# A decoder layer on eight cores: the context's keys computed once and put into rows by twelve DMAs, five fill matmuls, new orders of work

**Trace summary.** The page is one execution under the profiler, slowest core; times in us unless marked ns, Lnnn a source line. Parts: engine busy times, 40 slices in busy tenths (PEclk is TensorE's granted clock), DMA queues, the critical chain, the costliest instruction groups (busy, mean ns, idle before and its releaser), DMA issues.

```text
span 83.3 us, 2086 instructions; the slowest of 8 cores (82.3 to 83.3 us)
## 1 busy us (share of the span) xinstructions
PE 73.7 (89%) x723; PEld 48.9 (59%) x723; DVE 59.3 (71%) x132; ACT 47.9 (58%) x114; POOL 31.8 (38%) x80
## 2 busy tenths in 40 slices
PE   4999997999998895869999799999999999999900
PEld 1315765754455363444565365655788999999800
DVE  5932697788699519999696977996106989785750
ACT  1405460668755776129587787888984813886200
POOL 7894758781503634777604664002000020002020
PEclk9999999999999999999999999999999999999997
DMA  0978100043311000021521200000000000000001
GB/s 5 267 150 295 58 1 1 1 126 140 122 71 57 1 0 12 0 89 47 126 86 50 97 30 0 1 1 8 1 0 8 0 0 0 0 0 26 14 0 32
DMA packets 3017, 4.00 MB, mean 48 GB/s; under 512 B 928, under 2 KB 1440, under 8 KB 3008
## 3 DMA queue, kind: packets, MB, share of 16 engines
q1 hardware_dynamic: 2816, 3.79, 16.3%
q10 hardware_dynamic: 192, 0.08, 0.4%
HBM read 3.71 MB, written 0.13 MB: 46 GB/s over the span
## 4 chain that ended last, share of the span: by engine, by line
issue 35%; PE 32%; DVE 17%; POOL 6%; DMA 3%; ACT 2%; POOLq 1%; SPq 0%
DVE neg_max L1055 10%; PE ps_key L441 6%; PE ps_score L402 5%; PE ps_score L426 4%; PE ps_u L463 3%; POOL q_spread L324 3%; DMA q_spread<-max_rows 3%; POOL rstd L295 3%; PE ps_x L484 2%; PE ps_score L411 2%; DVE q_cross L1031 1%; DVE q_own L1023 1%; PE ps_x L498 1%; DVE max_rows L1050 1%; PE ps_u L484 1%
## 5 line engine op out<-in xcount | busy, mean ns | idle before, releaser
L1055 DVE TENSOR_REDUCE neg_max<-ps_score 128x4 fp32r<-128x2048 f32 (+2 forms) x16 | 26.0, 1624 | 4.3 <-PE ps_score L426 4.3
L808 ACT ACTIVATE probs<-ps_key 128x512 f32<-128x512 f32 x44 | 24.5, 596 | 4.8 <-PE ps_key L441 3.9
L295 POOL TENSOR_TENSOR rstd<-var_eps,minus_half 128x1 f32<-128x1 f32 x6 | 3.3, 552 | 27.8 <-DVE var_eps L1077 27.7
L441 PE MATMUL ps_key<-q_spread,k_cross 128*128 128x512 f32 x32 | 12.7, 462 | 0.8 <-DMA q_spread<-max_rows 0.8
L324 POOL TENSOR_SCALAR q_spread<-q_cross 32x128 fp32r<-32x128 f32 x32 | 9.3, 291 | 7.0 <-issue 3.6
L344 POOL TENSOR_SCALAR_AFFINE_SELECT probs<-probs 128x512 f32<-128x512 f32 x8 | 5.8, 728 | 9.7 <-ACT probs L808 9.6
L463 PE MATMUL ps_u<-probs,v_cross 128*32 128x128 f32 x256 | 9.2, 277 | 0.0
L579 PE MATMUL ps_score<-x2T,w 128*128 128x128 f32 x64 | 8.7, 276 | 0.0
L441 PEld LDWEIGHTS ps_key<-q_spread,k_cross 128*128 128x128 f32 x32 | 5.5, 191 | 4.5 <-ACT probs L808 1.8
L579 PEld LDWEIGHTS ps_score<-x2T,w 128*128 128x128 f32 x64 | 8.0, 193 | 0.1
L463 PEld LDWEIGHTS ps_u<-probs,v_cross 128*32 128x32 f32 x256 | 6.3, 110 | 2.6 <-issue 1.5
(11 more groups left out here) (122 smaller groups left out, 116.3 us busy)
## 6 DMA issues: line engine op xcount, KB each, us to landing
w<-w_dram SPq DMA_DIRECT2D x8, 256.0 KB, 3.6
cross_pack<-cross_pack_dram SPq DMA_DIRECT2D x1, 384.0 KB, 6.6
x_pack<-x_pack_dram SPq DMA_DIRECT2D x1, 256.0 KB, 3.6
ctxT_in<-ctx_dram SPq DMA_DIRECT2D x1, 256.0 KB, 4.8
w_k_cross<-w_k_cross_dram SPq DMA_DIRECT2D x1, 256.0 KB, 6.0
q_spread<-max_rows SPq DMA_DIRECT2D x16, 2.0 KB, 1.6
tok_pack<-tok_pack_dram SPq DMA_DIRECT2D x1, 196.0 KB, 6.6
x_pack<-x_pack_dram SPq DMA_DIRECT2D x1, 144.0 KB, 3.1
```

Of the source, the lines that this page charges most:

```text
L441: mm(ps_key[:, KEY_BANK[s], :], (k_cross if u.cross else k_own)[:, u.j, u.order[c] * P:(u.order[c] + 1) * P], q_spread[:, u.t, u.j, :], st ...
L808: nc.scalar.activation(probs[:, s % PROB_BUFS, :], ps_key[:, KEY_BANK[s], :], ACT.Exp, scale=SCALE)\
L1055: v.tensor_reduce(out=neg_max[:, u.n, 0:ROW:MAX_STEP], in_=ps_score[:, :, 0:u.keys], axis=AX.X, op=ALU.max, negate=True).then_inc(max_read, 1)
```

**Old kernel.**

| what | before |
|---|---|
| time, median of 2 | 85.6 us (85.41 and 85.8) |
| the profiled execution: time, span | 85.18 us, 83.3 us |
| spans of the 8 cores | 82.3 to 83.3 us |
| PE busy | 73.7 us, 89% |
| DVE busy | 59.3 us, 71% |
| ACT busy | 47.9 us, 58% |
| POOL (GpSimd) busy | 31.8 us, 38% |
| granted PE clock, mean of each core | 0.972 to 0.995 |
| cross_keys L484 on the chain that ended last | ps_x 2%, ps_u 1% of the span |
| neg_max L1055 (the maxima), x16 | 26.0 us busy, mean 1624 ns |

**Reference program.**

```python
def _layernorm(x, axis=-1, eps=1e-05):
    m = jnp.mean(x, axis=axis, keepdims=True)
    v = jnp.var(x, axis=axis, keepdims=True)
    return (x - m) / jnp.sqrt(v + eps)
...
    def _L0_attn_ref(x, W_DKV, W_UK, W_UV, W_UQ, W_O):
        ...   # 16 heads of 8; keys and values from a latent of 32; causal softmax
        c_kv = x @ W_DKV
        k = (c_kv @ W_UK).reshape(b, t, h, hd)
        v = (c_kv @ W_UV).reshape(b, t, h, hd)
        q = (x @ W_UQ).reshape(b, t, h, hd)
...
    def _L0_xattn_ref(query, kv_source, w_q, w_k, w_v, w_o):
        q = (query @ w_q.T).reshape(B, T_q, N_HEADS, HEAD_DIM)
        k = (kv_source @ w_k.T).reshape(B, T_kv, N_HEADS, HEAD_DIM)
        v = (kv_source @ w_v.T).reshape(B, T_kv, N_HEADS, HEAD_DIM)
        scale = HEAD_DIM ** (-0.5)
        attn = jax.nn.softmax(jnp.einsum('bqhd,bkhd->bhqk', q, k) * scale, axis=-1)
        out = jnp.einsum('bhqk,bkhd->bqhd', attn, v).reshape(B, T_q, D_MODEL)
        return out @ w_o.T
...
    def _L0_ffn_ref(x, Wg, W1, W2):
        probs = jax.nn.softmax(jnp.einsum('btd,de->bte', x, Wg), axis=-1)
        top_w, top_i = jax.lax.top_k(probs, TOP_K)
        top_w = top_w / (jnp.sum(top_w, axis=-1, keepdims=True) + 1e-08)
        ...
        h = jnp.square(jax.nn.relu(jnp.einsum('td,edh->teh', xt, W1)))
        y = jnp.einsum('teh,ehd->ted', h, W2)
        out = jnp.einsum('te,ted->td', combine, y)
...
    x = _layernorm(x + _L0_attn_ref(x, ...), axis=-1)
    x = _layernorm(x + _L0_xattn_ref(x, ctx_1024, ...), axis=-1)
    x = _layernorm(x + _L0_ffn_ref(x, ...), axis=-1)
```

**Change tried.** The context's keys are now one product for all heads: ACT gathers the 128 columns of the weights that are not repeated (gather_w_k), PE makes one product into ps_u, ACT rounds it (kc_hi), and DVE subtracts (kc_low). Twelve DMAs of the SP queue then copy 32 rows each of kc_hi or kc_low to every fourth row of k_cross, one for each of 3 parts and 4 groups, two after each of the maxima's moves of units 1 to 6; a thirteenth fills the rows of ones. Rows of a cross head are thus ordered by dimension and then part, where they were ordered by part and then dimension; GpSimd reorders the columns of the query weights to match (order_w_q), DVE builds the column of factors for the queries' low parts, and the row of the maximum moves from 24 to 27. The loads of w1 follow units 6 to 9 instead of 2 to 5, those of w2 units 10 to 13 instead of 8 to 11. Five matmuls on zeros (fill) stand on PE between turn_ctx(1) and project_out(1). The orders on PE, ACT and DVE are changed in all three stages; the parts of the order not shown are moves of whole steps by a few places.

```diff
-ROW_LOW_K, ROW_LOW_Q, ROW_MAX = HD, 2 * HD, 3 * HD
+PARTS = ROW // HD
+ROW_LOW_K, ROW_LOW_Q, ROW_MAX = HD, 2 * HD, 3 * HD + PARTS - 1
+PART_LOW_Q, PART_ONE = 2, 3
 
...
-W1_AFTER, W2_AFTER = UNITS[2:6], UNITS[OWN_UNITS:OWN_UNITS + 4]
+KEYS_AFTER = UNITS[1:7]
+KEY_MOVES = [(j, part) for j in range(NG) for part in range(3)]
+W1_AFTER, W2_AFTER = UNITS[6:10], UNITS[10:14]
 W1_PIECE, W2_PIECE = E * HID // len(W1_AFTER), E // len(W2_AFTER)
...
-        kc_hi = sb("kc_hi", [P, 2, TC], F32R)
+        kc_hi, kc_low = sb("kc_hi", [P, TC], F32R), sb("kc_low", [P, TC], F32R)
+        w_k_once, w_q_by_part = sb("w_k_once", [P, P]), sb("w_q_by_part", [P, NG * P])
+        ones = sb("ones", [P // PARTS, TC])
+        low_turn, low_q_cross = sb("low_turn", [P, ROW]), sb("low_q_cross", [P, ROW])
...
+            sp.wait_ge(cross_set, 1)
+            sp.dma_start(k_cross[PART_ONE:P:PARTS, :, :].bitcast(F32),
+                         ones[:, None, :].broadcast_to([P // PARTS, NG, TC])).then_inc(kc_moved, 16)
...
+                for j, part in KEY_MOVES[u.n * 2 - 2:u.n * 2] if u in KEYS_AFTER else ():
+                    sp.wait_ge(kc_split, 1)
+                    source = kc_low if part == 1 else kc_hi
+                    sp.dma_start(k_cross[part:P:PARTS, j, :].bitcast(F32),
+                                 source[ROW * j:ROW * j + ROW, :].bitcast(F32)).then_inc(kc_moved, 16)
                 if u in W1_AFTER:
...
+            def order_w_q():
+
+                nonlocal whole
+                pool.wait_ge(cross_in, 16)
+                after_spreads()
+                by_part = w_q_cross.rearrange("p (h s d) -> p h d s", h=H, s=PARTS)
+                pool.tensor_scalar(w_q_by_part[:, :].rearrange("p (h d s) -> p h d s", h=H, s=PARTS), by_part, 1.0, 0.0,
+                                   ALU.mult, ALU.add).then_inc(w_q_ordered, 1)
+                whole = w_q_ordered, 1
...
+            order_w_q()
...
+            def fill(u, n):
+
+                pe.wait_ge(u_read, u.n)
+                for _ in range(n):
+                    mm(ps_u[:, P:], idle[:, 0:P], idle[:, P:], start=True, stop=True)
+
...
-            def cross_keys(j):
+            def cross_keys():
 
                 pe.wait_ge(ctx_in, 16)
-                pe.wait_ge(wk_in, 16)
-                if ps_context[j] is ps_x:
-                    claim_x((kc_stacked, j + 1))
-                elif j == 0:
-                    pe.wait_ge(q_stacked, 2)
-                else:
-                    pe.wait_ge(kc_stacked, j)
-                mm(ps_context[j][:, :], w_k_cross[:, j * P:(j + 1) * P], ctxT_in[:, :], start=True, stop=True)\
-                    .then_inc(kc_full, 1)
+                pe.wait_ge(q_stacked, 2)
+                pe.wait_ge(w_k_gathered, 1)
+                mm(ps_u[:, :], w_k_once[:, :], ctxT_in[:, :], start=True, stop=True).then_inc(kc_full, 1)
 
             def own_values():
...
-                    last = mm(out[:, (j - j0) * P:(j - j0 + 1) * P], w_q_cross[:, j * P:(j + 1) * P],
+                    last = mm(out[:, (j - j0) * P:(j - j0 + 1) * P], w_q_by_part[:, j * P:(j + 1) * P],
...
             project_k(0)
+            project_k(1)
             project_q(1)
             put_mask(own[0])
-            project_k(1)
             scores_by_query(own[0])
             project_q(2)
             put_mask(own[1])
             project_k(2)
             scores_by_query(own[1])
-            cross_keys(0)
+            cross_keys()
             put_mask(own[2])
             scores_by_query(own[2])
             own_values()
@@ -622,44 +648,41 @@
             put_mask(own[3])
             scores_by_query(own[3])
             cross_values()
-            scores_by_key(own[1], 0)
             put_mask(own[4])
             scores_by_query(own[4])
-            cross_keys(1)
-            cross_keys(2)
+            scores_by_key(own[1], 0)
+            values(own[0], 0)
             scores_by_key(own[2], 0)
             put_mask(own[5])
             scores_by_query(own[5])
-            values(own[0], 0)
+            values(own[1], 0)
+            turn_outputs(own[0])
             scores_by_key(own[3], 0)
-            cross_keys(3)
-            values(own[1], 0)
+            values(own[2], 0)
             put_mask(own[6])
             scores_by_query(own[6])
-            values(own[2], 0)
             scores_by_key(own[4], 0)
             values(own[3], 0)
-            turn_outputs(own[0])
+            scores_by_key(own[4], 1)
             turn_outputs(own[1])
             turn_outputs(own[2])
             turn_outputs(own[3])
             put_mask(own[7])
             scores_by_query(own[7])
+            scores_by_key(own[5], 0)
             turn_ctx(0)
-            scores_by_key(own[4], 1)
-            scores_by_key(own[5], 0)
             project_out(0)
+            scores_by_key(own[5], 1)
             values(own[4], 0)
             values(own[4], 1)
-            scores_by_key(own[5], 1)
             scores_by_key(own[6], 0)
+            scores_by_key(own[6], 1)
             values(own[5], 0)
             values(own[5], 1)
             turn_x(0)
-            scores_by_key(own[6], 1)
-            scores_by_key(own[7], 0)
             project_q_cross(0, 0)
             project_q_cross(0, 1)
+            scores_by_key(own[7], 0)
             scores_by_key(own[7], 1)
             scores_by_query(cross[0])
             values(own[6], 0)
@@ -672,6 +695,9 @@
             turn_outputs(own[7])
             scores_by_query(cross[1])
             turn_ctx(1)
+            fill(cross[0], 1)
+            fill(cross[0], 2)
+            fill(cross[0], 2)
             project_out(1)
             scores_by_key(cross[0], 0)
             scores_by_key(cross[0], 1)
...
             values(cross[0], 3)
             scores_by_key(cross[1], 0)
             scores_by_key(cross[1], 1)
+            turn_x(1)
             scores_by_query(cross[3])
-            turn_x(1)
             scores_by_key(cross[1], 2)
+            project_q_cross(1, 0)
             scores_by_key(cross[1], 3)
-            project_q_cross(1, 0)
             values(cross[1], 0)
             values(cross[1], 1)
             values(cross[1], 2)
+            values(cross[1], 3)
             scores_by_key(cross[2], 0)
             scores_by_key(cross[2], 1)
             scores_by_query(cross[4])
             scores_by_key(cross[2], 2)
+            project_q_cross(1, 1)
             scores_by_key(cross[2], 3)
-            project_q_cross(1, 1)
-            scores_by_key(cross[3], 0)
-            scores_by_key(cross[3], 1)
-            values(cross[1], 3)
-            scores_by_query(cross[5])
-            scores_by_key(cross[3], 2)
-            scores_by_key(cross[3], 3)
             values(cross[2], 0)
             values(cross[2], 1)
             values(cross[2], 2)
+            scores_by_key(cross[3], 0)
+            scores_by_key(cross[3], 1)
+            scores_by_query(cross[5])
             values(cross[2], 3)
+            scores_by_key(cross[3], 2)
+            scores_by_key(cross[3], 3)
+            turn_outputs(cross[0])
...
-            def round_cross_k(j):
-                act.wait_ge(kc_full, j + 1)
-                if j >= 2:
-                    act.wait_ge(kc_stacked, j - 1)
-                nc.scalar.activation(kc_hi[:, j % 2, :], ps_context[j][:, :], ACT.Identity, bias=one_k).then_inc(kc_rounded, 1)
+            def gather_w_k():
+                act.wait_ge(wk_in, 16)
+                copy(w_k_once[:, :].rearrange("p (h d) -> p h d", d=HD),
+                     w_k_cross[:, :].rearrange("p (h r) -> p h r", r=ROW)[:, :, 0:HD]).then_inc(w_k_gathered, 1)
+
+            def round_cross_k():
+                act.wait_ge(kc_full, 1)
+                copy(kc_hi[:, :], ps_u[:, :]).then_inc(kc_rounded, 1)
...
+                dve.wait_ge(cross_set, 4)
+                v.scalar_tensor_tensor(q_cross[:, j0:j1, rows], q_hi[:, j0:j1, rows].bitcast(F32), low_q_cross[:, 0:1],
                                        ps_q_cross[t][half][:, 0:(j1 - j0) * P].rearrange("p (j q) -> p j q", q=P),
                                        op0=ALU.mult, op1=ALU.add).then_inc(q_stacked, 1)
 
-            def stack_cross_k(j):
-
-                dve.wait_ge(kc_rounded, j + 1)
-                v.scalar_tensor_tensor(k_cross[:, j, :], kc_hi[:, j % 2, :].bitcast(F32), low_k, ps_context[j][:, :],
-                                       op0=ALU.mult, op1=ALU.add).then_inc(kc_stacked, 1)
+            def split_cross_k():
+
+                dve.wait_ge(kc_rounded, 1)
+                v.tensor_tensor(kc_low[:, :], ps_u[:, :], kc_hi[:, :].bitcast(F32), ALU.subtract).then_inc(kc_split, 1)
 
...
+            v.memset(ones[:, :], 1.0).then_inc(cross_set, 1)
+            v.memset(low_turn[:, :], 0.0).then_inc(cross_set, 1)
+            dve.wait_ge(cross_set, 2)
+            v.memset(low_turn[:, PART_LOW_Q:ROW:PARTS], -1.0).then_inc(cross_set, 1)
+            dve.wait_ge(cross_set, 3)
```

(140 more changed lines are left out.)

**Outcome.** The edit cost 5.0% of the run time.

The changed kernel took 90.23 us (median of 11, 89.5 to 91.21); the kernel before took 85.93 us on the same chip (median of 10). The ratio is 1.0505, 95% interval 1.0458 to 1.0552: 5% slower.

A forecast was written before the change was run, and what follows sets the result against it. It took PE's almost gapless chain of waits (about 14 to 25 us), then a nearly full PE, as the bound. Sum: 85.6 - 2.3 + 0.5 + 0.2 - 0.3 = 83.7 us, range 82.2 to 85.5 us.

The forecast's parts named there:

- Work taken off PE and DVE: Before the first cross unit: three key products (2.84 us) leave PE, some 2.2 us leaves DVE; counted as 2.3 us gained.
- The cost of the SP queue: Units 1 to 6: two key moves add about 1.1 us each; unit 3's maxima a bit late, 0.5 us off the gain.
- The strongest way to the other side: Key moves delay maxima's moves and land late: 2 us lost in own units, 1 us after, 86.7 us; slower had 0.08.
- Late key rows at the first cross unit: In the slower case, the last key moves land after the cross queries are ready, losing 1 us at the first cross unit.
- The five fills of the change: Fill matmuls on PE, at most 2.2 us in all, mostly falling in PE's waits; counted as 0.2 us lost.
- the new orders in the later stages: From the cross units to the end, new orders close a few gaps on nearly full PE; put at 0.3 us gained.

**Why the prediction was wrong.**

The forecast was 83.7 us (82.2 to 85.5), faster; measured were 90.23 us, slower, where the kernel before took 85.93 us.

**The main cause.** Twelve copies of the context's keys, issued on the SP queue (SyncE's) at about 0.6 us each, made the small DMAs behind them late, those that bring each unit's maxima to q_spread. PE then waited 1.35 us for one of them on core 0 (1.35 to 1.89 us on the eight cores), and the granted TensorE clock fell from 1.00 to 0.50 for 13 us. With eight matmuls on zeros put into that one wait, and nothing else changed, the clock stayed at 1.00 and the time was 85.95 us: the half clock cost 4.3 us. With the same copies issued by ScalarE in place of SyncE, without those matmuls, the time was 83.83 us: the queue's lateness cost the other 2.1 us (85.95 - 83.83; both ran beside the same runs of the kernel before, ratios 0.9986 and 0.9724).

**Work taken off PE and DVE, put at 2.3 us ahead of the first cross unit: the work went, but that stretch got only 1.0 us shorter.** Three context products and most of four stacking steps were to leave the path. With the copies issued by ScalarE, where the clock holds, PE was busy 70.5 to 71.9 us on the eight cores in place of 73.2 to 73.9 us, and DVE 57.7 us in place of 59.3 us (1.6 us less, where 2.2 us were forecast). But from PE's first product for the context's values to the first cross scores it took 15.1 to 15.3 us, in place of 16.2 us. PE waited for other steps instead, on core 0 for 0.39 us for masked probabilities and for 0.48 us for a transposed copy. The whole time fell all the same by 2.0 us against the kernel before beside it (83.83 and 85.84 us; ratio 0.9724, 0.9627 to 0.9821), as the stages behind the first cross scores were 0.7 us shorter too, and the start 0.4 us, which is no more than cores differ by there. So a saving was there and was hidden; that it comes near the forecast is in part luck.

**The cost of the SP queue, put at 0.5 us: the term that was mis-sized.** The cost of a pair of copies was read rightly from the queue's rows: about 1.1 us forecast, 1.23 us measured (one pair took 1.66 us). The mistake was to compare the queue's 1.6 us a unit with unit 3 alone and to stop there: PE started unit 3's product by key at 20.01 us after a wait of 0.23 us, near the 20.5 us of the forecast. But a unit took 1.9 us of the queue, unit 2's move, the first behind the copies, already went out 1.9 us after its maxima were ready, because the first pair waited for the subtraction, and unit 4's move 2.1 us after; it landed 2.6 us after its issue began (2.6 to 3.1 us on the eight cores), where the median landing is 1.7 us. The lateness was worth 2.1 us at full clock, four times the forecast. The traces split it: with the same load moved back, the late issues alone made the stretch to the first cross scores 1.1 us longer on the mean, and on five of eight cores PE waited a further 0.61 to 0.99 us for unit 7's move, which stood right behind a 256 KB load of w1 on the queue. The forecast had no term for that load, though the change had moved it there.

**The clock, not in the sum at all: the step that failed.** The forecast took a wait of PE to cost its own length. Here a wait of 1.35 us in an already thinned stretch (PE busy for 0.65 of 2 us, where it had been busy for all of them before the change) cost 4.3 us more, as all PE work for 13 us ran at 1.2 GHz: a product by key 0.73 us in place of 0.46 us on the mean. The rows before the change showed a clock of 1.00 in every 10 us stretch to 70 us, with PE busy 9.3 of 10 us between 20 and 30 us. The change took three products out of exactly that stretch and put DMAs in front of what PE waits for. Where the stretch was full again, by matmuls on zeros or by moves in time, the clock held. The strongest way to the other side that the forecast named, late moves of the maxima and 86.7 us, had half of the mechanism right (the moves were late, the keys at the first cross unit were not) and lacked this multiplier.

**Late key rows at the first cross unit: not seen.** The copies ended with an issue at 26.3 us on core 2, and the first cross scores waited for the queries (0.65 us, for q_cross), not for the keys.

**The five fills of the change, put at a loss of 0.2 us, and the new orders in the later stages, put at a gain of 0.3 us: small.** From the first cross maxima to the end core 0 took 50.75 us before and 50.4 us after. From the first cross scores to the end the mean of the eight cores was 51.7 us before, 51.5 us with the eight more fills and 51.0 us with the copies issued by ScalarE. What the five fills cost by themselves was not measured; they stood at a later place than the wait that mattered.

**Why every execution lost.** The metric is the slowest core, and the clock falls core by core. In one execution of the changed kernel (90.23 us), a core with a mean clock of 0.999 had a span of 82.5 us and one with 0.912 had 88.2 us. In each of the twelve executions the slowest core had a mean clock of 0.896 to 0.923.

**What stays open.** The split of the 2.1 us rests on traces of one execution each. With the load moved back and the wait filled, four runs took 84.42, 85.37, 85.70 and 88.79 us, which by itself is no proof. Nor is it shown what decides whether a wait costs the clock. In the kernel before with thirteen copies added to the queue, one core waited 2.10 us for a move and fell to 0.50, one waited 1.93 us for the same move and did not fall, and one waited 0.64 us, kept it then, and ran at 0.50 from 36 to 42 us.

**What to carry to other kernels.**

A DMA queue that carries a small transfer on the critical path is a resource to be summed like an engine: add up all its issues per round, compare with the round as it will be after the change, and follow the lateness to the last round, not to the first. When a change takes matmuls out of a full stretch, ask of each new wait of PE not only how long it is but whether the clock survives it (in the traces here the length alone did not tell); one run with fill matmuls in that wait tells the two costs apart. Put copies that nobody waits for soon on another engine's queue (here ScalarE's, 90.23 to 83.83 us), and keep large loads from standing right before small transfers that PE waits for.

**What the hardware showed that I had not expected.**

- In the changed kernel a wait of 1.35 us, in 2 us with PE 0.65 us busy, was followed by 13 us at clock 0.50, though PE was busy 12.13 of those 13 us. Eight matmuls on zeros of 384 columns (1.47 us in all) in its place kept the clock at 1.00.
- In the kernel before with the thirteen copies, one core waited 2.10 us and was at 0.50 from 32 to 42 us, another waited 1.93 us at the same product and a third 0.65 us, and neither fell.
- An issue on the SP queue is not of fixed length: the second of two 256 KB loads in a row took 0.42 us once and 2.01 us 3 us later, and a copy of the keys 0.54 to 0.59 us, but 0.93 to 1.41 us once on each core.
- A small DMA behind large ones lands late: a maxima's move of 2 KB, issued 1.5 us behind two 256 KB loads, took 4.9 us to land in place of 1.7 us and held PE up for 2.80 us. The Trainium skill (DMA: Bandwidth & Descriptors, "Queues, rings and completion order") says that descriptors on each DMA engine are consumed in ring order; that the small move comes late behind the large loads agrees with it.
- ScalarE issued the twelve copies at 0.48 to 0.70 us each between its own steps, and its exponentials did not become the bound: 83.83 us.
